# Loads of the start-up stage reordered over two queues, a one-pass sort product, and selections spread over three PSUM banks

**Trace summary.** The page is one execution under the profiler, slowest core; times in us unless marked ns, Lnnn a source line. Parts: engine busy times, 40 slices in busy tenths (PEclk is TensorE's granted clock), DMA queues, the critical chain, the costliest instruction groups (busy, mean ns, idle before and its releaser), DMA issues.

```text
span 307.9 us, 6593 instructions
## 1 busy us (share of the span) xinstructions
PE 283.7 (92%) x2126; PEld 264.9 (86%) x2126; DVE 195.4 (63%) x323; ACT 138.4 (45%) x243; POOL 110.4 (36%) x96
## 2 busy tenths in 40 slices
PE   8439985899999999999999999999999999999993
PEld 2328873799999999998999899999999899999993
DVE  1027426268786757687777776766778777876621
ACT  2222455364644544545454544635364636355500
POOL 6033572716160808080807070625243434220000
PEclk9997999599999999999999999999999999999998
DMA  7999408997566473736373737282837373621122
GB/s 268 350 408 406 125 17 184 208 214 230 164 181 197 98 235 85 267 89 246 98 245 85 256 85 252 78 240 67 233 110 239 96 195 91 193 67 39 36 77 60
DMA packets 43357, 52.43 MB, mean 170 GB/s; under 512 B 7617, under 2 KB 38721, under 8 KB 40866
## 3 DMA queue, kind: packets, MB, share of 16 engines
q0 software_dynamic: 4128, 27.76, 27.1%
q1 hardware_dynamic: 37730, 21.23, 26.0%
q10 hardware_dynamic: 1440, 2.59, 2.4%
HBM read 18.65 MB, written 8.39 MB: 88 GB/s over the span
## 4 chain that ended last, share of the span: by engine, by line
PE 83%; DMA 6%; ACT 3%; DVE 2%; issue 2%; POOL 1%; SPq 1%; POOLq 0%; ACTq 0%; DVEq 0%
PE bank L825 56%; PE bank L758 16%; PE bank L724 7%; DMA sort_consts<-sort_consts_dram 6%; PE bank L745 3%; DVE h L606 1%; POOL xt_lo L326 1%; ACT h_split L406 1%; ACT xt_hi L406 1%; PE bank L701 1%; DVE ag L585 1%; ACT silu L449 1%; ACT ag_hi L406 0%; PE bank L714 0%; POOL ag_lo L330 0%
## 5 line engine op out<-in xcount | busy, mean ns | idle before, releaser
L825 PE MATMUL bank<-h_split,down_t 128*128 128x256 f32 (+1 forms) x1408 | 185.9, 285 | 0.7 <-issue 0.6
L825 PEld LDWEIGHTS bank<-h_split,down_t 128*128 128x128 f32 (+1 forms) x1408 | 175.5, 191 | 5.5 <-issue 5.3
L611 DVE TENSOR_TENSOR h_split<-h,h_split 128x512 fp32r<-128x512 f32 x96 | 88.5, 922 | 38.1 <-ACT h_split L406 38.1
L406 ACT ACTIVATE h_split<-h 128x512 fp32r<-128x512 f32 (+2 forms) x97 | 58.2, 600 | 82.7 <-DVE h L606 78.7
L606 DVE TENSOR_TENSOR h<-silu,bank 128x512 f32<-128x512 f32 x96 | 61.4, 639 | 36.4 <-ACT silu L449 35.5
L337 POOL TENSOR_TENSOR w_slot<-w,slot_mask 128x1024 fp32r<-128x1024 f32 x15 | 28.7, 1913 | 131.2 <-DVE w L600 131.2
L449 ACT ACTIVATE silu<-bank 128x512 f32<-128x512 f32 x96 | 53.3, 556 | 45.9 <-PE bank L758 45.9
L326 POOL TENSOR_TENSOR xt_lo<-x_ring,xt_hi 128x1024 fp32r<-128x1024 f32 x16 | 39.1, 2444 | 16.7 <-ACT xt_hi L406 16.7
L619 DVE SCALAR_TENSOR_TENSOR x_ring<-bank,down_scale,x_ring 128x256 f32<-128x256 f32 x64 | 30.5, 476 | 8.3 <-PE bank L825 8.3
L758 PE MATMUL bank<-w,ag_lo 128*128 128x256 f32 (+1 forms) x154 | 25.3, 283 | 0.1
L758 PEld LDWEIGHTS bank<-w,ag_lo 128*128 128x128 f32 (+1 forms) x154 | 21.1, 188 | 0.6 <-issue 0.6
(11 more groups left out here) (85 smaller groups left out, 194.9 us busy)
## 6 DMA issues: line engine op xcount, KB each, us to landing
ag_lo<-ag_all POOLq DMA_DIRECT2D x7, 1376.0 KB, 7.1
ag_hi<-ag_all POOLq DMA_DIRECT2D x6, 1376.0 KB, 7.4
x_ring<-x_in_dram SPq DMA_DIRECT2D x120, 64.0 KB, 2.1
out_dram<-x_ring SPq DMA_DIRECT2D x120, 64.0 KB, 2.0
h_split<-w_gu_dram POOLq DMA_DIRECT2D x3, 1024.0 KB, 13.5
down_t<-w_down_dram POOLq DMA_DIRECT2D x4, 704.0 KB, 24.3
ag_all<-ag_hi SPq DMA_DIRECT2D x6, 344.0 KB, 6.8
ag_all<-ag_lo SPq DMA_DIRECT2D x6, 344.0 KB, 6.4
```

The source lines that it names most:

```text
L406: return nc.scalar.activation(dst, src, ACT.Copy)
L611: nc.vector.tensor_tensor(split_part(g, 1, c), used(h, s % 2, c), split_part(g, 0, c), ALU.subtract).then_inc(lo_ready, 1)
L825: last = nc.tensor.matmul(y_ps[q % 2], down_t[0:size, c, n, :], h_split[0:size, g % 2, part, n, :], start=start, stop=stop)
```

**Timings so far.**

| | before |
|---|---|
| median of three runs (lowest to highest) | 309.56 us (308.06 to 309.63) |
| the profiled execution, its time / its span | 309.95 us / 307.9 us |
| TensorE busy (matmul) | 283.7 us, 92% of the span |
| VectorE, ScalarE, GpSimd busy | 195.4, 138.4, 110.4 us |
| mean granted TensorE clock | 0.981 |
| first use of the raw weights (VectorE and ScalarE casts) | 10.43 and 10.60 us |
| ScalarE begins to split x of group 0 / B | 15.31 / 18.52 us |
| VectorE takes the ids / the sort constants | 18.33 / 21.84 us |
| VectorE has the order (conversion of the sorted ids) | 25.04 us |
| GpSimd splits the last piece of `ag` / third group of x | 43.86 / 54.75 us |

**Reference program.**

```python
def cond(x, A, B, ids):                       # x 128x32x512, A 8x512x16, B 8x16x512
    Bx = einsum('bni,bri->bnr', x, B[ids])
    return einsum('bnr,bor->bno', Bx, A[ids])

def ffn(x, gate_w, gate_s, up_w, up_s, down_w, down_s):
    gate = x @ (gate_w.astype(float32) * gate_s).T
    up = x @ (up_w.astype(float32) * up_s).T
    return (silu(gate) * up) @ (down_w.astype(float32) * down_s).T

out = x + ffn(cond(x, A, B, ids), gate_w, gate_s, up_w, up_s, down_w, down_s)
```

**Change tried.**

1. The SP queue no longer brings a part of the raw weights. It brings, in this order: one row of scales, the ids (two forms), the sort constants, B, two pieces of broadcast scales, the selection constants, the down scales. The ACT queue brings A, the whole raw piece in one transfer of 1 MB (before: two of 512 KB, one on each queue), and x of group 0. A and B now land in the tile `h`, which frees a slot of the ring of x, and the x loads wait for less.
2. The operands of the two sort products are bf16 (before: fp32), one pass each.
3. ScalarE splits B before x of group 0, and takes the third gate step before x of group 1.
4. The six selections go to banks 7, 4, 5, 4, 5, 4 (before: all bank 7). `select(1)` comes before `down_ranks(1)`, `spread_u(1)` before the last gate step of group 0, and `select(4)` and `select(5)` both into the first step of group 1. The first `down` block, which uses bank 4, waits for the last selection's copy.
5. VectorE scales pieces 3, 4 and 5 of `ag` before it splits h low, one place earlier than before.

```diff
@@ -37,7 +37,6 @@
 X_RING = 6
 SR = HALVES * R
 UW = 2 * SR
-SPREAD_AFTER = 3
 SLICES = (15, 15, 15, 15, 14, 14)
 
 IOTA, KEY_ROW, COLS = 0, P, 2 * P
@@ -113,12 +112,13 @@
 
         ids_row, slot_row = sort_tile(0, I32), sort_tile(1, I32)
         key_row, before = sort_tile(2, F32), sort_tile(3, F32)
-        permute, ids_wide = sort_tile(4, F32), sort_tile(5, F32)
+        permute, ids_wide = sort_tile(4, BF16)[:, 0:NB], sort_tile(5, BF16)[:, 0:NB]
         ids_col = sb("ids_col", [P, 1], I32)
         slot_col = sb("slot_col", [P, 1], I32)
         key_col = sb("key_col", [P, 1], F32)
         place = sb("place", [P, 1], F32)
         ids_f = sb("ids_f", [P, 1], F32)
+        batch_bf = sb("batch_bf", [P, 1], BF16)
         table_scratch = sb("table_scratch", [P, 1], F32)
         order = sb("order", [1, NB], I32)
         sorted_ids = sb("sorted_ids", [P, NB], I32)
@@ -130,8 +130,7 @@
         one_slot_mask = sb("one_slot_mask", [P, NG], F32)
 
         xr = sb("x_ring", [P, X_RING * XW], F32)
-        a_f = xr[:, 2 * XW:2 * XW + DC * P]
-        b_f = xr[:, 2 * XW + DC * P:2 * XW + 2 * DC * P]
+        w_raw = xr[:, XW:3 * XW].bitcast(I32)
         scales = xr[:, 3 * XW:3 * XW + AGW]
         ag = sb("ag", [P, 2, CW], F32)
         scale_row = ag[0:1, :, :].rearrange("p a b -> p (a b)")
@@ -158,20 +157,20 @@
         first_w = [w_slot[:, 0, 0, :], w_slot[:, 0, 1, :]]
         h = sb("h", [P, 2, CW], F32)
         warm = sb("warm", [P, CW], BF16)
-        w_raw = [x.bitcast(I32) for x in (xr[:, XW:2 * XW], h[:, :, :].rearrange("p a b -> p (a b)"))]
+        a_f, b_f = h[:, 0, :], h[:, 1, :]
 
         bank = [ctx.enter_context(nc.psum_tensor(f"bank{n}", [P, CW], F32)) for n in range(8)]
         gate_ps, up_ps = [bank[0], bank[2]], [bank[1], bank[3]]
         y_ps = [bank[4][:, 0:GT], bank[5][:, 0:GT]]
         u_ps, w_ps = bank[6][:, 0:GT], bank[7][:, 0:GT]
         ag_ps = [bank[4], bank[5]]
-        sel_ps, sort_ps = bank[7], bank[7]
+        sel_ps, sort_ps = [bank[7], bank[4], bank[5], bank[4], bank[5], bank[4]], bank[7]
 
         warm_ready, table_in = sem("warm_ready"), sem("table_in")
         sort_consts_in, ids_in = sem("sort_consts_in"), sem("ids_in")
         consts_in, a_in, b_in = sem("consts_in"), sem("a_in"), sem("b_in")
         scales_in, down_scale_in = [sem(f"scales_in{n}") for n in range(NC)], sem("down_scale_in")
-        raw_in, raw_cast = [sem("raw_in0"), sem("raw_in1")], [sem("raw_cast_dve"), sem("raw_cast_act")]
+        raw_in, raw_cast = sem("raw_in"), [sem("raw_cast_dve"), sem("raw_cast_act")]
         w_in = [sem(f"w_in{n}") for n in range(2 * NC)]
         dw_in = [sem(f"dw_in{n}") for n in range(DC)]
         sort_step, consts_ready = sem("sort_step"), sem("consts_ready")
@@ -247,10 +246,13 @@
         @block.sync
         def _(sp):
             sp.dma_start(scale_row, s_gu[:, 0:2 * CW]).then_inc(scales_in[0], 16)
-            sp.dma_start(w_raw[0], w_gu[:, 0:2 * CW]).then_inc(raw_in[0], 16)
             sp.dma_start(ids_row, ids.rearrange("(o b) -> o b", o=1).to_broadcast([P, NB])).then_inc(ids_in, 16)
             sp.dma_start(ids_col[:, :], ids.rearrange("(b o) -> b o", o=1)).then_inc(ids_in, 16)
             sp.dma_start(kf[:, :], sort_consts).then_inc(sort_consts_in, 16)
+            sp.dma_start(b_f, lora_b).then_inc(b_in, 16)
+            for n in range(1, NC):
+                at, width = 2 * CHUNKS[n][0], 2 * CHUNKS[n][1]
+                sp.dma_start(scales[:, at:at + width], s_gu[:, at:at + width].to_broadcast([P, width])).then_inc(scales_in[n], 16)
             sp.dma_start(kb[:, :], sel_consts).then_inc(consts_in, 16)
             sp.dma_start(down_scale[:, :], s_down).then_inc(down_scale_in, 16)
 
@@ -287,10 +289,9 @@
                                          part[s * SR:(s + 1) * SR, :].bitcast(F32)).then_inc(slots_in, 16)
 
             sp.wait_ge(order_ready, 1)
-            sp.wait_ge(raw_cast[0], 1)
+            for cast in raw_cast:
+                sp.wait_ge(cast, 1)
             load_x(1)
-            sp.wait_ge(a_split, 1)
-            sp.wait_ge(b_split, 1)
             load_x(2)
             sp.wait_ge(ag_scaled, 2 * NC)
             load_x(3)
@@ -406,12 +407,8 @@
                 return nc.scalar.activation(dst, src, ACT.Copy)
 
             act.dma_start(a_f, lora_a).then_inc(a_in, 16)
-            act.dma_start(w_raw[1], w_gu[:, 2 * CW:4 * CW]).then_inc(raw_in[1], 16)
+            act.dma_start(w_raw, w_gu[:, 0:4 * CW]).then_inc(raw_in, 16)
             act.dma_start(x_slot(0), x_first).then_inc(x_loaded[0], 16)
-            act.dma_start(b_f, lora_b).then_inc(b_in, 16)
-            for n in range(1, NC):
-                at, width = 2 * CHUNKS[n][0], 2 * CHUNKS[n][1]
-                act.dma_start(scales[:, at:at + width], s_gu[:, at:at + width].to_broadcast([P, width])).then_inc(scales_in[n], 16)
             act.wait_ge(warm_ready, 1)
             nc.scalar.activation(table_scratch[:, :], warm[:, 0:1], ACT.Silu).then_inc(table_in, 1)
 
@@ -425,7 +422,7 @@
 
             def sel_copy(n):
                 act.wait_ge(sel_ready, n + 1)
-                copy(ag_all[:, ag_columns(n)], sel_ps[:, 0:w_width(n)]).then_inc(sel_copied, 1)
+                copy(ag_all[:, ag_columns(n)], sel_ps[n][:, 0:w_width(n)]).then_inc(sel_copied, 1)
 
             def x_high(g):
                 act.wait_ge(x_loaded[g % X_RING], x_loads(g))
@@ -457,13 +454,13 @@
 
             act.wait_ge(a_in, 16)
             copy(a_hi[:, :, :].rearrange("p c n -> p (c n)"), a_f).then_inc(a_hi_ready, 1)
-            act.wait_ge(raw_in[1], 16)
-            copy(gt(0)[:, 2 * CW:4 * CW], w_raw[1]).then_inc(raw_cast[1], 1)
+            act.wait_ge(raw_in, 16)
+            copy(gt(0)[:, 2 * CW:4 * CW], w_raw[:, 2 * CW:4 * CW]).then_inc(raw_cast[1], 1)
             scale_copy(0)
             scale_copy(1)
-            x_high(0)
             act.wait_ge(b_in, 16)
             copy(b_hi[:, :, :].rearrange("p c n -> p (c n)"), b_f).then_inc(b_hi_ready, 1)
+            x_high(0)
             ag_high(0)
             ag_high(1)
             w_high(0)
@@ -475,8 +472,8 @@
             take_gate(0, 1)
             split_high(0, 1)
             ag_high(4)
+            take_gate(0, 2)
             x_high(1)
-            take_gate(0, 2)
             split_high(0, 2)
             ag_high(5)
             take_gate(0, 3)
@@ -495,8 +492,9 @@
             for g in range(1, NG):
                 for c in range(NS):
                     take_gate(g, c)
-                    if g == 1 and c < 2:
-                        sel_copy(4 + c)
+                    if g == 1 and c == 0:
+                        sel_copy(4)
+                        sel_copy(5)
                     if c == 2 and g + 1 < NG:
                         w_high(g + 1)
                     if c == 3 and g + 2 < NG:
@@ -527,14 +525,15 @@
             dve.wait_ge(a_hi_ready, 1)
             nc.vector.tensor_tensor(a_lo[:, :, :].rearrange("p c n -> p (c n)"), a_f, a_hi[:, :, :].rearrange("p c n -> p (c n)"),
                                     ALU.subtract).then_inc(a_split, 1)
-            dve.wait_ge(raw_in[0], 16)
-            nc.vector.tensor_copy(gt(0)[:, 0:2 * CW], w_raw[0]).then_inc(raw_cast[0], 1)
+            dve.wait_ge(raw_in, 16)
+            nc.vector.tensor_copy(gt(0)[:, 0:2 * CW], w_raw[:, 0:2 * CW]).then_inc(raw_cast[0], 1)
             dve.wait_ge(ids_in, 32)
             nc.vector.tensor_scalar(slot_row, ids_row, SLOTS - 1, None, ALU.bitwise_and)
             then(nc.vector.tensor_scalar(slot_col[:, :], ids_col[:, :], SLOTS - 1, None, ALU.bitwise_and))
             dve.wait_ge(sort_consts_in, 16)
             nc.vector.scalar_tensor_tensor(key_row, slot_row, float(NB), key_iota, ALU.mult, ALU.add)
             nc.vector.tensor_copy(ids_f[:, :], ids_col[:, :])
+            nc.vector.tensor_copy(batch_bf[:, :], batch_no)
             then(nc.vector.scalar_tensor_tensor(key_col[:, :], slot_col[:, :], float(NB), key_no, ALU.mult, ALU.add))
             nc.vector.tensor_scalar(ids_wide, iota, 0.0, ids_f[:, 0:1], ALU.mult, ALU.add)
             then(nc.vector.tensor_scalar(before, key_row, key_col[:, 0:1], None, ALU.is_lt))
@@ -628,14 +627,14 @@
             ag_stage(2)
             take_consts()
             make_h(0, 0)
+            ag_stage(3)
             split_low(0, 0)
-            ag_stage(3)
             make_h(0, 1)
+            ag_stage(4)
             split_low(0, 1)
-            ag_stage(4)
             make_h(0, 2)
+            ag_stage(5)
             split_low(0, 2)
-            ag_stage(5)
             find_slot_masks()
             make_h(0, 3)
             split_low(0, 3)
@@ -683,7 +682,7 @@
 
             def sort_products():
                 pe.wait_ge(permute_ready, 1)
-                nc.tensor.matmul(sort_ps[0:1, 0:NB], batch_no, permute, start=True, stop=True)
+                nc.tensor.matmul(sort_ps[0:1, 0:NB], batch_bf[:, :], permute, start=True, stop=True)
```

(27 more changed lines are left out.)

**Outcome.** The edit cost 0.55% of the run time.

The changed kernel is slower: 309.73 us (median of 20 runs, 308.42 to 312.91) against 308.25 us for the kernel before (20 runs, 306.94 to 309.97). The ratio is 1.0055, with a 95% interval from 1.0035 to 1.0074. Of all runs, one counted as slow (310.56 us, with the sixth selection moved) and is left out of that kernel's ratio.

What follows compares the result with a forecast made beforehand. The prediction took the DMA queues to bind start-up, with TensorE busy without pause from about 59 us. Its terms, 1.6 + 2.0 - 0.8 = 2.8 us of 309.56 us, went with a forecast of 306.6 us, between 304.0 and 309.2.

Steps and rivals of the forecast that it cites:

- All that counts is before 59 us: TensorE is busy without pause from about 59 us, so the change wins only what it moves that point forward.
- A transfer of 128 rows costs its queue about the same time whatever its size, so the raw piece's leaving brings the sort constants to 15 or 16 us: SP queue at start-up: without the raw weights, sort constants land at 15 or 16 us instead of 21.7 us.
- B lands at 18 us or a little later, hardly before its 18.5 of now: SP queue at start-up: B, behind the sort constants, lands at 18 us or a little later, against 18.5 us.
- The product moves from 24.45 us to 22.8 us, 1.6 us won: TensorE at start-up: the first product with B starts near 22.8 us in place of 24.45 us, winning 1.6 us.
- Three banks and the new places gain 2.0 us beyond the shift: Selections, 42 to 53 us: waits of 1.28 and 1.25 us vanish; third group's product moves about 2 us beyond the start-up shift.
- The first down block's wait for the last copy costs 0.8 us: First down block: waiting for the last selection's copy adds about 0.8 us of new TensorE idleness.
- The one-pass sort products lie off the path: Sort products at start-up: no longer on the path to the first product with B; no size given.
- The way to the other side: B at 22 us or later: Start-up: late B delays the first product 2.5 us; time about 311.5 us; chance of slower by over 0.5%: 0.08.

Runs made afterwards that it cites:

- selection half: Kernel before with only the three banks, new selection places, down block's wait, earlier scaling and third gate step; old loads and sort: 307.97 us, ratio 0.9981.
- start-up half: Kernel before with only the new loads, tiles and waits, B split ahead of x, and bf16 sort products; selections unmoved: 310.16 us, ratio 1.0059.

**Why the prediction was wrong.**

The forecast was 306.6 us, between 304.0 and 309.2, from a gain of 1.6 + 2.0 - 0.8 = 2.8 us on 309.56 us, which gives 306.8 us. Measured was a loss of 1.5 us: 309.73 against 308.25 us, ratio 1.0055 (1.0035 to 1.0074).

**The main cause: in the changed kernel ScalarE splits x of group 0 only after B, and B now stands behind both forms of the ids and the sort constants on SP's queue.** B lands at 19.3 to 19.9 us, and its own split (0.6 us), x's high part (1.05 us) and GpSimd's low part (2.36 us) follow. In the three traces with this order, the first product with B starts at 23.5, 23.6 and 24.05 us. With the old loads it started at 21.5 and 21.9 us in two of three traces. With x split ahead of B, and nothing else different from the changed kernel, the product starts at 20.78 us and the kernel takes 306.28 us, 0.9953 of before (0.9931 to 0.9975). Four combinations, all with the old selections, separate the two parts (the new loads go with the one-pass sort products): new loads with B first 310.16 us (1.0059); new loads with x first 307.24 us (0.9960); old loads with B first 308.39 us (1.0002); old loads with x first, the kernel before, 308.4 to 308.6 us. The order does harm only when B comes late, and the loads do harm only with that order.

Point by point:

- *All that counts is before 59 us.* Right in kind. What the experiments moved early came through at the end: 3.3 us at the first product gave 3.1 to 3.4 us of time. In single executions it is blurred: in the eight traces, from the spread of the third group at 61 to 66 us to the end took between 241.8 and 244.2 us.
- *A transfer of 128 rows costs its queue about the same time whatever its size, so the raw piece's leaving brings the sort constants to 15 or 16 us.* Right in kind, and slightly too early: VectorE took them at 16.2 to 16.3 us in the four traces of variants with the new loads, and at 17.38 us in the changed kernel's. The start of 21.7 us was the late one of three: with the old loads VectorE took them at 18.9 and 19.0 us in two other executions. On the changed kernel's SP queue the 0.5 KB of ids landed 12.6 us after issue, the 130 KB of sort constants 15.2, the 256 KB of B 17.3. The Trainium skill, "DMA: Bandwidth & Descriptors", section "Queues, rings and completion order", says that each engine serves its queues in turn, packet by packet. These landings do not contradict it, but no run here shows the turns themselves, and that the bytes of a transfer hardly count is read from these rows alone.
- *B lands at 18 us or a little later, hardly before its 18.5 of now.* It landed at 19.9 us in the changed kernel, at 19.3 to 19.5 us in four variants with the same loads. This term was short by 1.3 to 1.9 us, and since x's split hangs on it, so was the first product: 24.05 us in place of the forecast 22.8. (A landing at 18.0 us and the three splits give 22.0 us, so the forecast 22.8 us took B at about 18.7 us.) And "of now" was a late execution: with the old loads B was there at 15.4 and 15.5 us in two others, so the new place on SP's queue puts it back by about 4 us.
- *The product moves from 24.45 us to 22.8 us, 1.6 us won.* This is the step that failed, in its starting point as much as in its end. The 24.45 us came from one profiled execution of 309.95 us, while 20 runs of that kernel have a median of 308.25 us. In it the raw weights landed 9.2 to 9.4 us after issue, and all behind them some 3 us late; in two other executions with the same loads they took 4.6 to 6.0 us, and the product started at 21.52 and 21.90 us. Against a start near 21.7 us, a start at 22.8 us is itself a loss of 1.1 us. Measured it is a loss of about 2 us. Two other traces do not tell how often the late landing occurs in the kernel before.
- *Three banks and the new places gain 2.0 us beyond the shift.* Only in part: both waits before selections vanished, and the third group's product with B moved from 57.16 to 55.29 us, although the work of group 0 had moved little at its start. But other waits took their place, 6.0 us of idleness up to the first down block against 6.1 us before, and an estimated 0.8 us of the 1.9 us came because four gate products and the fifth selection, just ahead of it, ran at the full clock (1.05 us in all) and not at the low one (1.80 us). By the spread of the third group's product (`spread_u(2)`) nothing was left. With the old loads that spread came 40.64 us after the first product with B with the new selections, and 40.61 us after it with the old ones.
- *The first down block's wait for the last copy costs 0.8 us.* Mis-sized. The wait row reads 0.55 us, and the sixth selection had also moved ahead of the block (0.8 us at the low clock). The block then ran all its 15 products at 1.2 GHz, in 3.52 us. That slowness is not shown to come of the wait: with the old selections and no wait the block took 1.95, 2.68, 3.00 and 3.40 us in four traces, and 3.40 us with the sixth selection moved away. With that selection one place earlier, in a stretch that is idle anyway, the kernel took 307.42 us, about 2.3 us less than the changed one; its one trace is of a late execution and does not show where all of this came from. The selection half as it is, run alone, nets only 307.97 us against 308.36 (0.9981, 0.9959 to 1.0003), which is not clear of zero.
- *The one-pass sort products lie off the path.* They did: they ended near 19.5 us in the changed kernel, and the first product waited 4.6 us more.
- *The way to the other side: B at 22 us or later.* It named the right mechanism, with too late a landing. A B at 19.9 us is enough, because the old start-up was faster in two of three traces.

The two halves add up in the medians within their noise: +1.8 us for the start-up half, -0.4 us for the selection half, and +1.5 us for both.

**What to carry to other kernels.**

When a load is put behind others in a queue, look at what stands behind its consumer in program order: a long two-engine preparation of something that has long landed belongs ahead of the wait for the late one. And before a gain of one or two microseconds is counted from a wait in a start-up full of transfers, compare the profiled execution's own time with the spread of the other runs: if it is at the edge of them, its landing times may be too, as they were here. When a block of matmuls is made to wait for a copy, put the work that the copy waits for into a gap that exists already: here that brought about 2.3 us.

**What was not expected of the hardware.**

- The same loads landed in two ways. Two raw pieces of 512 KB on two queues took 9.2 and 9.4 us after issue in one execution, and 4.6 us and 5.9 or 6.0 us in two others; as one transfer of 1 MB on one queue they took 8.7 to 9.7 us in five traces. Which of the two an old-load execution meets moves the first product with B by 2.6 to 2.9 us. What decides it was not tried.
- A stretch at the low clock outlasted the idleness ahead of it. In the changed kernel the granted clock was 0.66 in the mean from 55 to 65 us (before: 0.72), although TensorE was idle for less than a microsecond of that stretch; the 2.51 us of idleness lay ahead of it, and the granted clock fell near its end and was 0.50 from 55.3 us to the end of the down block. The Trainium skill, "TensorE: Matmul & The Clock Gate", section "What's actually happening", gives two levels, 1.2 and 2.4 GHz; the rows agree, with down blocks of 15 products at 3.5 us or 1.95 us. The block of 2.68 us in the trace of before changed level inside: its granted clock was 0.50 from 58.92 to 60.0 us and 1.00 from 60.8 us on.
